# Routing stage: two buffers of turned tokens, one bank of logits, another order of turns and logits in the tail

## What was changed

hT becomes two buffers, laid in a room of SBUF that the attention stage no longer needs. pL holds the logits of all batches and is copied out once, at the end of the stage. On TensorE the order stays as it was up to batch 4; then turn 6 goes ahead of logits 5 and turn 7 ahead of logits 6, and turns 6 and 7 write into the banks of the output product. ScalarE normalises batch 6 ahead of copying batch 5, and VectorE copies the turned tokens of batches 6 and 7.

```diff
--- before.py
+++ after.py
@@ -1238,16 +1238,27 @@
     nc, division = S.nc, S.division
     ctx, sb, ps, sem = scope(S, "r")
     with ctx:
-        hT = sb("hT", [P, KD, SEQ])
+        hT = [S.inputs.room[:, j, :].rearrange("p (k t) -> p k t", k=KD) for j in range(2)]
         nb = Norm(S, sb, sem)
         nb.use_shift(sb, sem)
         pH = ps("pH", [P, KD, SEQ])
         pY = [ps(f"pY{j}", [P, TPB, D]) for j in range(2)]
-        pL = ps("pL", [P, TPB, E])
+        pL = ps("pL", [P, NT, E])
         pD = ps("pD", [P, SEQ])
         zeros, zeroed, cleared = sb("zeros", [P, ZROWS, D]), sem("zeroed"), sem("cleared")
         kept = sem("kept")
-        yd, upd, trh, hte, ld, lkept = (sem(x) for x in ("yd", "upd", "trh", "hte", "ld", "lkept"))
+        yd, upd, trh, hte, hte_late, ld, lkept = (sem(x) for x in ("yd", "upd", "trh", "hte", "hte_late", "ld", "lkept"))
+        LAST_OUTPUT, ON_VECTOR = B - SCALED_AHEAD - 1, B - 2
+
+        def turned(b):
+            late = b - LAST_OUTPUT - 2
+            return pH if late < 0 else pY[late % 2][:, :, :].rearrange("p t d -> p (t d)").rearrange("p (k q) -> p k q", k=KD)
+
+        def take_turned(b, e, copy, taken):
+            e.wait_ge(trh, b + 1)
+            if b >= 2:
+                e.wait_ge(ld, b - 1)
+            copy(hT[b % 2], turned(b)[:, :, :]).then_inc(taken, 1)
 
         with nc.Block() as block:
             @block.tensor
@@ -1264,15 +1275,19 @@
 
                 def turn_normed(b):
                     nb.wait(e, b)
-                    if b:
-                        e.wait_ge(hte, b)
-                    turn(e, S, pH, S.BIG[:, tiles(b), :]).then_inc(trh, 1)
+                    if b <= LAST_OUTPUT + 1:
+                        if b:
+                            e.wait_ge(hte, b)
+                    else:
+                        e.wait_ge(upd, B)
+                    turn(e, S, turned(b), S.BIG[:, tiles(b), :]).then_inc(trh, 1)
 
                 def logits(b):
-                    e.wait_ge(hte, b + 1)
-                    if b:
-                        e.wait_ge(lkept, b)
-                    apply_weight(e, pL, hT, S.w["wg"]).then_inc(ld, 1)
+                    if b < ON_VECTOR:
+                        e.wait_ge(hte, b + 1)
+                    else:
+                        e.wait_ge(hte_late, b - ON_VECTOR + 1)
+                    apply_weight(e, pL[:, tiles(b), :], hT[b % 2], S.w["wg"]).then_inc(ld, 1)
 
                 output(0)
                 output(1)
@@ -1287,23 +1302,28 @@
                         output(b + SCALED_AHEAD)
                     if b + SCALED_AHEAD + 1 < B:
                         spread(b + SCALED_AHEAD + 1, 1)
-                    logits(b)
+                    if b <= LAST_OUTPUT:
+                        logits(b)
+                    elif b > LAST_OUTPUT + 1:
+                        logits(b - 1)
+                logits(B - 1)
 
             @block.scalar
             def _(e):
-                def take_turned(b):
-                    e.wait_ge(trh, b + 1)
-                    if b:
-                        e.wait_ge(ld, b)
-                    e.activation(hT[:, :, :], pH[:, :, :], ACT.Copy).then_inc(hte, 1)
-
-                for b in range(-1, B):
-                    if b >= 0:
-                        take_turned(b)
-                    if b + 1 < B:
-                        nb.activate(e, b + 1, S.X[:, tiles(b + 1), :], S.BIG[:, tiles(b + 1), :])
-                    if b == -1:
-                        division.cut_high(e, LATE)
+                def copy(out, src):
+                    return e.activation(out, src, ACT.Copy)
+
+                def normalise(b):
+                    nb.activate(e, b, S.X[:, tiles(b), :], S.BIG[:, tiles(b), :])
+
+                normalise(0)
+                division.cut_high(e, LATE)
+                for b in range(ON_VECTOR - 1):
+                    take_turned(b, e, copy, hte)
+                    normalise(b + 1)
+                normalise(ON_VECTOR)
+                take_turned(ON_VECTOR - 1, e, copy, hte)
+                normalise(B - 1)
 
             @block.sync
             def _(e):
@@ -1326,28 +1346,28 @@
 
             @block.vector
             def _(e):
-                for i in range(B + 2):
-                    if i < B:
-                        x = S.X[:, tiles(i), :]
-                        e.wait_ge(yd, i + 1)
-                        e.scalar_tensor_tensor(out=x, in0=pY[i % 2][:, :, :], scalar=S.tg[:, 0:1], in1=x,
-                                               op0=ALU.mult, op1=ALU.add).then_inc(upd, 1)
-                        if i and i + SCALED_AHEAD - 1 < B:
-                            division.scale(e, pD, i + SCALED_AHEAD - 1, 1)
-                        e.wait_ge(upd, i + 1)
-                        if i >= 2:
-                            e.wait_ge(nb.shifted, 2 * i - 2)
-                            nb.wait(e, i - 2)
-                        nb.stats(e, i, i % 2, x)
-                        if i == 0:
-                            division.invert(e, LATE)
-                        if i == 1:
-                            division.cut_low(e, LATE)
-                        if i + SCALED_AHEAD < B:
-                            division.scale(e, pD, i + SCALED_AHEAD, 0)
+                for i in range(B):
+                    x = S.X[:, tiles(i), :]
+                    e.wait_ge(yd, i + 1)
+                    e.scalar_tensor_tensor(out=x, in0=pY[i % 2][:, :, :], scalar=S.tg[:, 0:1], in1=x,
+                                           op0=ALU.mult, op1=ALU.add).then_inc(upd, 1)
+                    if i and i + SCALED_AHEAD - 1 < B:
+                        division.scale(e, pD, i + SCALED_AHEAD - 1, 1)
+                    e.wait_ge(upd, i + 1)
                     if i >= 2:
-                        e.wait_ge(ld, i - 1)
-                        e.tensor_copy(S.logit[:, tiles(i - 2), :], pL[:, :, :]).then_inc(lkept, 1)
+                        e.wait_ge(nb.shifted, 2 * i - 2)
+                        nb.wait(e, i - 2)
+                    nb.stats(e, i, i % 2, x)
+                    if i == 0:
+                        division.invert(e, LATE)
+                    if i == 1:
+                        division.cut_low(e, LATE)
+                    if i + SCALED_AHEAD < B:
+                        division.scale(e, pD, i + SCALED_AHEAD, 0)
+                for b in range(ON_VECTOR, B):
+                    take_turned(b, e, e.tensor_copy, hte_late)
+                e.wait_ge(ld, B)
+                e.tensor_copy(S.logit[:, :, :], pL[:, :, :]).then_inc(lkept, 1)
     S.division.ctx.close()
     S.inputs.ctx.close()
     S.values.ctx.close()
```

## The computation

```python
x = x + tanh(g_xattn[0]) * (attention_output @ wo.T + bo)
h = layernorm(x)                       # the expert layer's input
scores = softmax(h.reshape(N, D) @ wg) # N = 4096, D = 256, 8 experts
gates, idx = top_k(scores, 2)
```

## The kernel as it stood

| | |
|---|---|
| median of 3 runs | 1637.36 us (1636.45 to 1640.37) |
| the profiled execution's own time | 1638.76 us |
| span of the profile | 1636.8 us |
| TensorE busy over the span | 1461.8 us (89%) |
| VectorE busy | 1287.1 us (79%) |
| ScalarE busy | 1012.0 us (62%) |
| routing stage, first to last instruction | 443.7 to 509.8 us |

### Profiler output for the unedited kernel

One profiled execution on the slowest core, in us unless ns is written; L12 is line 12 of the kernel. 1 busy time (PEld: TensorE's weight loads), 2 busy tenths in 40 slices (PEclk: granted clock), 3 DMA queues, 4 the chain that ended last, 5 costly groups with the idle time before them and its releaser, 6 DMA issues. The chain is left out here.

```text
span 1636.8 us, 29399 instructions
## 1 busy us (share of the span) xinstructions
PE 1461.8 (89%) x10910; PEld 952.2 (58%) x10910; DVE 1287.1 (79%) x2140; ACT 1012.0 (62%) x1750; POOL 637.2 (39%) x957
## 2 busy tenths in 40 slices
PE   7989999999994399999999999869979999999846
PEld 6853333333483299999999999745533333333534
DVE  6889999999575766666665564379889999999687
ACT  5648999999642144444444444335549999999544
POOL 4315555556031234344442332255425555553120
PEclk9989999999995599999999999979979999999976
DMA  9975555555262122222222221168845555554103
GB/s 288 331 207 110 128 127 129 127 126 127 85 234 87 45 62 90 73 84 94 68 81 91 73 80 36 45 197 291 245 93 125 127 124 128 127 126 103 34 0 103
DMA packets 118748, 198.64 MB, mean 121 GB/s; under 512 B 29568, under 2 KB 63680, under 8 KB 117584
## 3 DMA queue, kind: packets, MB, share of 16 engines
q1 hardware_dynamic: 83840, 111.22, 22.3%
q0 software_dynamic: 33360, 83.94, 20.5%
q10 hardware_dynamic: 1408, 1.61, 0.3%
HBM read 117.77 MB, written 77.87 MB: 120 GB/s over the span
## 5 line engine op out<-in xcount | busy, mean ns | idle before, releaser
L1141 ACT ACTIVATE i_room<-a_ring 128x512 f32<-128x512 f32 x1024 | 550.5, 605 | 61.2 <-PE a_ring L1077 13.8
L349 DVE TENSOR_REDUCE logit<-a_ring 128x2 f32<-128x1024 f32 x416 | 488.3, 1217 | 3.5 <-PE a_ring L343 3.5
L1088 PE MATMUL a_pout<-i_room,values 128*17 128x256 f32 x4096 | 309.4, 386 | 3.3 <-ACT i_room L1141 1.8
L1779 ACT ACTIVATE e_full<-e_pH,b1T 128x320 f32<-128x320 f32 x256 | 135.0, 527 | 246.6 <-PE e_pH L1720 235.8
L1728 PE MATMUL e_pY<-fc_w,e_hid_hi 128*128 128x512 f32 x640 | 237.2, 407 | 0.5 <-DVE e_hid_lo L1832 0.5
L1077 PE MATMUL a_ring<-i_qk 64*128 64x512 f32 x768 | 193.9, 503 | 19.0 <-DVE logit L349 16.3
L1729 PE MATMUL e_pY<-fc_w,e_hid_lo 128*128 128x256 f32 x640 | 179.9, 281 | 0.0
L1077 PEld LDWEIGHTS a_ring<-i_qk 64*128 64x128 f32 x768 | 72.6, 186 | 182.9 <-DVE logit L349 134.2
L1088 PEld LDWEIGHTS a_pout<-i_room,values 128*17 128x17 f32 x4096 | 74.7, 96 | 175.7 <-ACT i_room L1141 136.9
L1840 POOL DMA_INDIRECT w<-normed,slot_get x80 | 84.1, 1052 | 225.7 <-PE fc_turned L1705 199.5
L1832 DVE TENSOR_TENSOR e_hid_lo<-e_full,e_hid_hi 128x640 fp32r<-128x640 f32 x128 | 119.6, 934 | 55.7 <-ACT e_hid_hi L1788 55.7
(11 more groups left out here) (335 smaller groups left out, 2583.4 us busy)
## 6 DMA issues: line engine op xcount, KB each, us to landing
ks<-i_room SPq DMA_DIRECT2D x64, 256.0 KB, 4.1
outs<-a_osb SPq DMA_DIRECT2D x64, 256.0 KB, 3.4
qs<-i_room SPq DMA_DIRECT2D x60, 256.0 KB, 5.2
fc_raw<-in_L_ffn_fc_w SPq DMA_DIRECT2D x15, 1024.0 KB, 5.3
i_qk<-ks POOLq DMA_DIRECT2D x84, 128.0 KB, 3.4
i_qk<-qs POOLq DMA_DIRECT2D x84, 128.0 KB, 3.6
BIG<-outs SPq DMA_DIRECT2D x64, 128.0 KB
ytok<-r_zeros SPq DMA_DIRECT2D x8, 1024.0 KB, 10.3
```

The costliest lines, as they stand in the source:

```text
L349: return e.tensor_reduce(nmax[:, :].rearrange("p (x y t) -> p x y t", x=2, y=2)[:, :, p, t], pair[:, :, :], AX.X, ALU.max, negate=True)
L1088: mm = e.matmul(pout[32 * h:32 * h + VW, at], v[:, b * TPB + t, g * HG + h, :], pexp[t][:, h, at], start=(t == 0 and half == 0), stop=(t = ...
L1141: e.activation(pexp[t][:, 2 * p + hh, :], score_bank(n * U + i, hh), ACT.Exp).then_inc(exped, 1)
L1779: e.activation(full[s % 2][:, h * WIDE:(h + 1) * WIDE], pH[h][:, 0:WIDE], ACT.Silu, bias=S.b1T[:, n * KF + f:n * KF + f + 1]).then_inc(act, 1)
```

## Measured

New time over old: 0.9979, so close to no change.

The changed kernel takes 1635.22 us (median of 20 runs, 1632.27 to 1637.64), the kernel before in as many runs beside it 1638.57 us (1635.38 to 1641.60): ratio 0.9979, 95% interval 0.9972 to 0.9986, so 2.3 to 4.6 us less. The profiled span is 1633.6 us where it was 1636.8.

A forecast was written before the change was run, and what follows sets the result against it. TensorE was taken to bound the routing stage: turn 6 near 492.85 us, 14.3 of TensorE work and a 0.4 copy end it near 507.6 instead of 509.77, 2.1 less, giving 1635.2 us, range 1632.2 to 1637.8.

The forecast's parts named there:

- its sum: Routing stage's tail: turn 6 starts near 492.85 us, TensorE needs 14.3, the gathered copy 0.4; stage ends near 507.6, 2.1 less.
- turn 6 right behind batch 6's normalising: Tail: normalising batch 6 starts at 490.78 us, before ScalarE's copy, takes 2.06, and turn 6 starts near 492.85.
- The parts that were forecast to bring nothing: Routing body: second buffer, gathered logits and small copies taken off VectorE bring nothing, as their engines were waiting for TensorE.
- TensorE never rests in the body: Routing body: TensorE always busy, read from 2.00 of 2.00 us between 486 and 488 us.
- The term that was mis-sized: Tail from turn 6: two turns of 1.95 us and three logits of 3.6, less small overlaps, 14.3 us on TensorE.
- The gathered copy: End of the routing stage: one copy of all logits, eight times as wide, taken as 0.4 us.
- The clock: Tail: TensorE's granted clock falls from full to half near 492.6 us, and the same fall is expected after the change.
- The case of a clock that stays up through the whole tail: Tail: at full clock turns and logits would take half the time, and the gain would be near 8 us.
- The next stages: Behind the routing stage: the next stage is a chain on VectorE that takes the 2.1 us gain over unchanged.
- The other side: Tail: VectorE's wide copies or output bank reuse hold TensorE up, later transfers fall less well: 1639 us; slower had 0.04.

## Afterwards

### Why the prediction was right in time, and where its sum was off

The forecast was 1635.2 us, and the changed kernel took 1635.22. The routing stage is counted here from its first output product to the end of its last copy of logits, its tail from the start of turn 5 (the 8 transposes of batch 5).

**Where the time went.** The main cause is the order of work behind the last output product. Before, each of the last three batches was a chain of turn, copy and logits in which TensorE stood idle for 1.11 us at each copy, and batch 6's turn started 52.69 us into the stage. With turn 6 ahead of logits 5 and turn 7 ahead of logits 6, and with ScalarE normalising batch 6 ahead of copying batch 5, turn 6 starts at 49.15 us and TensorE doesn't wait again: the stage takes 63.21 us in place of 66.05, 2.84 us of the 3.2 us between the two spans and of the 3.35 us between the medians. With both orders put back and all copies made by ScalarE, but the two buffers and the gathered logits kept, the stage took 66.29 us and the kernel 0.9996 of the time before (0.9987 to 1.0005).

**Where luck helped.** The forecast took 2.1 us off 1637.36 us, the median of three runs before the change. Over 20 runs that kernel's median is 1638.57 us, 1.2 us more, and the gain is 3.35 us, also 1.2 us more than forecast. The two errors cancel, so the agreement to 0.02 us is luck; the way the tail gets shorter is not.

**Two orders are needed, on two engines.** The forecast put turn 6 right behind batch 6's normalising, near 492.85 us, which is 49.13 us into the stage; it started at 49.15. With TensorE's order alone put back the stage took 67.49 us, longer than before the change, and the kernel 0.9997 of the time before. With ScalarE's order alone put back turn 6 came 2.07 us later, the stage took 65.29 us and the kernel 0.9994 of the time before.

**The parts that were forecast to bring nothing.** The body of the stage didn't move: turn 5 starts 47.07 us into it before and 47.08 us after. That TensorE never rests in the body, as the forecast had it from a window of 2 us, isn't quite so: ahead of turn 0 it waited once for VectorE's softmax division, 1.05 us before and 1.06 us after. Copies of batches 6 and 7 on ScalarE instead of VectorE gave 62.97 us and 0.9978 of the time before (0.9968 to 0.9987), so their move is worth nothing. To say that the second buffer and the gathered logits bring nothing holds for the body alone. In the tail the new order uses them. With one buffer, logits 7 waited 1.39 us for their copy. And VectorE, no longer held until the logits of batch 4 are done, adds the last output product 1.8 us earlier (45.58 us into the stage, 47.36 before); batch 7 is normalised at 497.16, 1.33 us before turn 7 starts at 498.49. With the 1.8 us added back it would come about 0.5 us late, an estimate from these rows. The forecast didn't name this link, though its own sum needs it: it had batch 7 normalised near 496.5 us (52.8 us into the stage, measured 52.85), but in the kernel before the shift of batch 7 was ready only at 496.23 us, and normalising takes another 2.1.

**The term that was mis-sized.** From the start of turn 6 the forecast gave TensorE 14.3 us for two turns and three rows of logits; it took 13.60 us (493.46 to 507.06). Rows that stand alone were added, with too little off for their overlap. Back to back, a turn of 1.95 us has the next row start 1.74 to 1.76 us behind its own start, logits 5 to turn 7 is 3.27 us from start to start, and two logits together take 6.83 us, 3.4 each, where a row of logits that stands alone takes 3.58. That is the 0.7 us by which the forecast gain of 2.1 us falls short of the stage's 2.84. The gathered copy was taken as 0.4 us and took 0.42, with 0.19 for the last small copy before.

**The clock.** The forecast held that the granted clock falls to half just ahead of turn 6 after the change as before, and that the gain would be near 8 us if it didn't. It fell, 1.0 us behind the end of turn 5, and all turns and logits behind it ran at 1.2 GHz: a turn took 1.95 us there and 1.07 us at 2.4 GHz. In the six traces in which nothing was added to TensorE's work and two buffers or the old kernel were used, the fall came 0.8 to 1.3 us behind the end of turn 5, whatever came next. In one trace with one buffer in place of two, and in one with the gap filled by four matmuls of 512 columns, turn 6 and logits 5 ran at the full clock, and the fall came about one batch later, in or just behind the next gap of about 0.9 us. The case of a clock that stays up through the whole tail didn't come up, so its 8 us are untested. The Trainium skill, in "TensorE: Matmul & The Clock Gate", section "A second HAM failure mode: psum-queue depth-cycling", has the clock swing between its two levels where TensorE idles for short spells between groups of matmuls. The traces agree in that each fall came in or just behind a gap of 0.9 us or more. They also show that such a gap is not enough: the one of 1.05 us ahead of turn 0 passed at the full clock in all eight traces, and one of 0.99 us ahead of turn 6 in one. And in the changed kernel's tail the clock didn't swing back, though TensorE was busy for all 12 us between 494 and 506 us. What brings the fall stays open.

**The next stages.** The forecast had the next stage take the gain over unchanged. It did: that stage's chain on VectorE, from the end of the logits' copy to its last copy of l_held, takes 51.4 us before (509.77 to 561.17) and 51.5 after (507.52 to 558.99). Outside of the routing stage the two traced spans need 1570.75 and 1570.39 us.

**The other side.** Neither VectorE's wide copies (1.23 us, hidden behind logits) nor the reuse of the output banks held TensorE up: turn 6 waited for the normalising (0.99 us) and nothing behind it waited.

**What stays open.** The medians differ by 3.35 us and the stage by 2.84. The 0.5 us between them are less than the interval is wide (2.3 to 4.6 us less time), and the two traces differ by as much outside of the stage in both directions: the changed one begins the stage 0.59 us later and needs 0.95 us less behind it. Why the fall of the clock came a batch later in two kernels is open too.

### What to carry to other kernels

Where a loop that fills an engine ends, look at its last rounds by themselves: the producers have run out of work, and a chain that was hidden in the body stands exposed. Put what another engine must have next ahead of what can wait, on every engine of the chain; with only one of the two engines reordered this kernel kept a quarter of the stage's gain or none. A second buffer or a freed wait brought nothing here until the order used it, and an order may need both, so try them together and then take them out one by one. When a forecast hits far closer than the runs scatter, check its starting point and its gain apart.

### What the runs showed of the hardware

- Behind 48 us in which the windows of the changed kernel show a granted clock of 1.00 throughout (444 to 492 us), it fell to 0.50 at the end of an idle gap of 0.99 us; in the kernel before, within one of 1.11 us. Turns of 8 transposes went from 1.07 to 1.95 us and 16 matmuls of the logits from 1.85 to 3.58 us. Gaps as long didn't always do so: one of 1.05 us ahead of turn 0 passed at 1.00 in all eight traces, and one of 0.99 us ahead of turn 6 in the kernel with one buffer.
- Once at 0.50, the clock stayed there from 494 to 506 us, with TensorE busy for 12.00 of 12.00 us with transposes and matmuls of 8 columns.
- At that clock 16 matmuls of 128x8 took 3.58 us alone and 3.27 us from start to start in a chain.
- A PSUM copy of 128x1024 in float32 took 1.23 us on VectorE and 1.00 to 1.02 us on ScalarE.
